# Unread full-array fp32 products among the first chunk's attention maxima

**Trace summary.** One profiled execution on the slowest core, in us unless ns is written; L12 is line 12 of the kernel. 1 busy time (PEld: TensorE's weight loads), 2 busy tenths in 40 slices (PEclk: granted clock), 3 DMA queues, 4 the chain that ended last, 5 costly groups with the idle time before them and its releaser, 6 DMA issues.

```text
span 1716.9 us, 23671 instructions
## 1 busy us (share of the span) xinstructions
PE 1490.0 (87%) x7938; PEld 1155.5 (67%) x7938; DVE 1159.6 (68%) x2183; ACT 670.7 (39%) x968; POOL 549.7 (32%) x484
## 2 busy tenths in 40 slices
PE   5779999677787878683579999999999999999998
PEld 4643443344554545453468888888888889999997
DVE  4654774678777777776265576767766776777875
ACT  1313455432423242333111234433443436767763
POOL 0001122000101010104577223554454436666651
PEclk8855999788888889996779999999999999999999
DMA  3310000100000000000021144455455447777774
GB/s 117 129 38 0 0 0 1 52 1 0 13 1 12 0 12 0 13 1 15 16 71 31 53 140 123 124 146 143 105 146 142 139 95 228 211 214 229 217 223 123
DMA packets 53575, 142.77 MB, mean 83 GB/s; under 512 B 19410, under 2 KB 35922, under 8 KB 48068
## 3 DMA queue, kind: packets, MB, share of 16 engines
q1 hardware_dynamic: 29332, 112.48, 18.5%
q0 software_dynamic: 24192, 29.64, 9.7%
HBM read 118.47 MB, written 26.25 MB: 84 GB/s over the span
## 4 chain that ended last, share of the span: by engine, by line
PE 43%; issue 22%; DVE 14%; POOL 11%; ACT 5%; DMA 3%; SPq 1%; DVEq 0%; ACTq 0%; POOLq 0%
POOL acc L679 5%; PE ps L1721 5%; PE ps L1643 5%; PE ps L1683 4%; PE ps L335 4%; PE ps L337 4%; PE ps L336 4%; PE ps L1607 3%; PE ps L1698 3%; POOL x_rows_g L665 3%; DMA tabs_n<-table 2%; PE ps L1535 2%; PE ps L1593 2%; PE ps L1866 1%; PE ps L1867 1%
## 5 line engine op out<-in xcount | busy, mean ns | idle before, releaser
L335 PE MATMUL ps<-u_hi,w_hi 128*128 128x256 f32 (+2 forms) x968 | 337.2, 348 | 15.4 <-DVE prod_t L1456 8.2
L336 PE MATMUL ps<-u_lo,w_hi 128*128 128x256 f32 (+2 forms) x968 | 331.9, 343 | 0.0
L337 PE MATMUL ps<-u_hi,w_lo 128*128 128x256 f32 (+2 forms) x968 | 331.9, 343 | 0.0
L679 POOL DMA_INDIRECT acc<-e_rows,scatter_ids x110 | 195.7, 1779 | 296.4 <-ACT e_rows L917 194.6
L335 PEld LDWEIGHTS ps<-u_hi,w_hi 128*128 128x128 f32 x968 | 183.5, 190 | 40.5 <-DVE prod_t L1456 8.7
L337 PEld LDWEIGHTS ps<-u_hi,w_lo 128*128 128x128 f32 x968 | 184.1, 190 | 23.0
L1456 DVE TENSOR_TENSOR prod_t<-act_t,ps 128x512 f32<-128x512 f32 x138 | 94.7, 686 | 155.2 <-ACT act_t L895 154.8
L336 PEld LDWEIGHTS ps<-u_lo,w_hi 128*128 128x128 f32 x968 | 183.7, 190 | 21.2
L895 ACT ACTIVATE act_t<-ps 128x512 f32<-128x512 f32 x138 | 82.0, 595 | 270.0 <-PE ps L337 270.0
L1866 PE MATMUL ps<-w,hid_hi 128*128 128x256 f32 x552 | 154.3, 285 | 0.0
L1867 PE MATMUL ps<-w,hid_hi 128*128 128x256 f32 x552 | 153.3, 283 | 0.0
(11 more groups left out here) (287 smaller groups left out, 2945.0 us busy)
## 6 DMA issues: line engine op xcount, KB each, us to landing
raw_w<-e_w SPq DMA_DIRECT2D x39, 1416.0 KB, 6.1
raw_w<-e_w SPq DMA_DIRECT2D x39, 768.0 KB, 5.6
xT<-x_cols SPq DMA_DIRECT2D x6, 512.0 KB, 5.9
h<-x_rows SPq DMA_DIRECT2D x6, 512.0 KB, 6.6
u_dram<-x SPq DMA_DIRECT2D x6, 512.0 KB, 2.6
acc<-h SPq DMA_DIRECT2D x6, 512.0 KB, 2.7
out<-acc SPq DMA_DIRECT2D x5, 512.0 KB, 7.3
x_rows_g<-u_dram,gather_ids POOLq DMA_INDIRECT x110, 3.1
```

Of the source, the lines that this page charges most:

```text
L335: nc.tensor.matmul(outp, st_hi, mv_hi, start=start, stop=False)
L336: nc.tensor.matmul(outp, st_hi, mv_lo, start=False, stop=False)
L337: return nc.tensor.matmul(outp, st_lo, mv_hi, start=False, stop=stop)
L679: nc.gpsimd.indirect_dma_start(acc, bass.IndirectOffsetOnAxis(ap=scatter_ids[:, n:n + 1], axis=0), e_rows[:, t, :], None, compute_op=ALU.a ...
```

**Starting point.**

- median of three runs: 1716.77 us (1716.47 to 1717.98)
- profiled execution, its own time: 1718.8 us
- profiled execution, span: 1716.9 us
- TensorE matmuls busy: 1490.0 us (87%)
- VectorE busy: 1159.6 us (68%)
- ScalarE busy: 670.7 us (39%)
- GpSimd busy: 549.7 us (32%)
- mean granted TensorE clock: 0.911
- first chunk's maxima (24 matmuls): start at 106.59 us, 14.29 us busy
- first scores of the second pass: start at 124.18 us

**Task.**

```python
def _L0_attn_ref(embeddings, Wq, bq, Wk, bk, Wv, bv):
    x = embeddings.reshape(b * t, c)
    q = x @ Wq.T + bq
    k = x @ Wk.T + bk
    v = x @ Wv.T + bv
    scale = jnp.asarray(c, dtype=x.dtype) ** 0.5
    att = jax.nn.softmax(q @ k.T / scale, axis=-1)
    y = (att @ v).reshape(b, t, -1)
    return jnp.tile(y, (1, 1, HEADS))
```

**Change tried.** After each of the last twelve of the first chunk's 24 maxima, TensorE forms one more product of 128 rows, 128 weight columns and 128 moving columns in fp32. One of 512 moving columns follows before the transposes of the negated maxima, and one of 256 before the wait for their copies. All write bank 4, which nothing reads until the attention's own first product overwrites it. Their operands, the identity and the vectors, have been in place since the start.

```diff
             pe.wait_ge(s["qst_ready"], 1)
+            def whole_array(bank, n):
+                M(ps[:, bank, 0:n], ident[:, :], vec_sb[:, 0:2, :].rearrange("p a d -> p (a d)")[:, 0:n], start=True, stop=True)
+
             for n in range(3 * MAXG):
                 for_maxima(0, n)
+                if n >= 3 * MAXG // 2:
+                    whole_array(4, P)
+            whole_array(4, CW)
             transpose_maxima(0)
+            whole_array(4, 2 * P)
             pe.wait_ge(s["qmax_ready"], 1)
             scores(0, 0)
             attention(pe, attend)
```

**Estimate beforehand.** The prediction took TensorE at its lower clock, 1.2 GHz, as setting the pace where the change acts. 1716.8 - 17.5 gain + 3.5 cost = 1702.8 us, put at 1704 for a later rise, range 1699 to 1715.

**Effect.** The kernel now needs 0.97% less time.

The kernel takes 1699.84 us (median of five executions, 1698.44 to 1701.2) where the kernel before took 1716.47 us beside it (1715.32 to 1717.98): a ratio of 0.9903, 95% interval 0.9891 to 0.9915, or 16.6 us less. The profiled execution has a span of 1699.4 us after 1716.9, and a mean granted clock of 0.929 after 0.911.

A forecast was written before the change was run, and what follows sets the result against it.

The forecast's parts named there:

- the fourteen full products would lift the clock some 40 us earlier: First attention chunk: unread full products in TensorE's queue raise its clock near 120 to 126 us instead of about 166 us.
- the two products in the waits: Products of 512 and 256 columns before the first scores: counted as overrunning their waits by about 1 us together.
- products filling 32 columns are thin like those of 66 rows: First attention chunk: what ran at 0.50 clock was called thin, both products of 66 rows and products filling 32 columns.
- The gain, 17.5 us: First scores to transposes at 189.09 us: 64.9 us becomes 47.5 at full clock, saving about 17.5 us.
- The cost, 3.5 us: First chunk's maxima and waits: twelve products cost 4 us at low clock, two overrun about 1 us; taken as 3.5.
- TensorE sets the pace where the change acts: First attention chunk: TensorE was claimed to set the pace, at its lower clock of 1.2 GHz until about 166 us.
- the 0.93 of the prediction: Among the maxima at low clock: 0.43 us for a maximum's product, about 0.5 for a full product of 128 columns.
- The sum: Whole kernel: 1716.8 - 17.5 + 3.5 = 1702.8 us, then 1704 us allowing for a later rise.
- a late rise: Clock rising somewhat later than hoped in the first chunk: costs half of each microsecond of delay, bringing 1702.8 to 1704 us.
- The way to the other side: Mixed thin and full products leave the clock low, all 5 us of cost stay, 1722 us; slower was given 0.18.

**Why the prediction was right in its size, and where its steps missed.**

The main cause: in the kernel before, TensorE worked through the first chunk of the attention at 1.2 GHz, until about 166 us, though busy without a gap from 126 us; now it works through it at 2.4 GHz. From the first scores to the output transposes in the second chunk took 64.91 us and takes 45.99 us. That is 18.9 us against 0.7 us of cost before the first scores, and 16.6 us less in the median (1716.47 to 1699.84). Once up, the clock stood at 1.00 up to 276 us, over the chunk's own products, the same that left it at 0.50 for 40 us before.

**That the fourteen full products would lift the clock some 40 us earlier, near 120 to 126 us: right, though the moment came earlier.** It rose at about 117.4 us, 49 us earlier than before (166.4). The control is the run with the same fourteen products on 66 rows, each pair as long and TensorE without a gap: it took 1719.4 us, with the rise at about 170.7 us. The Trainium skill, in TensorE: Matmul & The Clock Gate, Part 1, What's actually happening, says that "the default state is throttled, and activity releases the throttle", and lets the gate follow how busy TensorE has been. The traces agree that work releases it; they differ in that busy time alone did not, for 40 us in the kernel before.

**That the two products in the waits enter the sum only as a cost, about 1 us together: wrong, and this is the step that missed.** They cost nothing that shows (0.83 and 0.24 us of idle time are left in the two waits), and they carry the gain. With the twelve alone the clock rose at 115 us and fell back at about 121.8 us, behind two waits of 1.68 and 0.67 us, and the kernel took 1717.5 us, as before. With the two alone, four of five executions took 1698 to 1700 us. Without the smaller one, of 256 columns, five of ten executions took 1698 to 1701 us and the other five 1718 to 1721 us. And with 66 rows in those two alone, at the same idle times, the kernel took 1718.7 us. The prediction asked when the clock would rise and never whether it would stay up through the two waits and into the chunk. That it did stay up was luck for the prediction: the two products that kept it up were in the change, but the prediction counted them as a price only.

**That products filling 32 columns are thin like those of 66 rows: not so as it was put.** With 128 rows and 32 columns in all fourteen the clock rose at about 130.8 us, just before the first scores, and the kernel took 1705.1 us; the first scores came 7.6 us later than after the change, since a maximum with such a product takes 1.29 us in place of 0.85. With 66 rows and 128 columns it did not rise early at all. Nor was all that ran at 0.50 thin: sixteen records of 128 rows, 128 weight columns and 48 moving ones, 97.55 to 101.20 us in the kernel before, did too, after an idle time of 1.11 us. The trace of before fits a difference between the two kinds, but does not prove it: the attention's own steps with maxima, in which 66-row products take most of the time, left the clock at 0.50, and it rose some 9 us after the chunk's last maxima (at 157.5 us), when the value products of 128 rows and 32 columns had a larger share.

**The gain, 17.5 us: right in mechanism, 1.4 low.** It was 18.9 us. The stretch from the first scores to the output transposes in the second chunk was put at one chunk of 26.8 us and 20.5 us of the next, and these, 47.3 us, were taken as 47.5. It took 45.99 us: one chunk and 19.2 us, so the part of the second chunk was put too long; no row was given for it.

**The cost, 3.5 us: mis-sized by 2.8.** It was 0.7 us (17.59 us from first maximum to first scores before, 18.30 after). That TensorE sets the pace where the change acts holds for the chunk's steps; among the maxima, where twelve of the products were put, VectorE did, with 14.4 us on the chain that ended last. A pair of a maximum and its full product takes 0.85 us at 1.2 GHz and not the 0.93 of the prediction, which took the product's share from a mean over both clock levels; only about half of the twelve ran at that level, and from there on VectorE's 0.60 us a maximum set the pace. So VectorE's stretch of maxima became 1.13 us longer (14.43 to 15.56). Behind it 0.42 us came back, as the four transposes took 0.60 us at 2.4 GHz in place of 1.01, and the 1 us for the two products in the waits did not arise.

**The sum.** 18.9 - 0.7 = 18.2 us would give 1698.3 us from 1716.5; measured were 1699.8. In the profiled pair 2.1 us were given back behind the attention. The sum of the forecast, 1702.8 us, was rounded up to 1704 for a late rise; there was none, and the time lies near the low end of the range.

**The way to the other side, 1722 us with no lift: it exists, a little cheaper.** With all fourteen on 66 rows the kernel took 1719.4 us, where the kernel before took 1717.1 beside it, so that the unread products cost 2.3 us in place of 5. With the two alone on 66 rows it took 1718.7 us, against 1716.9.

What stays open: how much the twelve add to the two. Four good executions of five without them and five of five with them don't tell these apart. Nor is it settled how much the product of 256 columns adds, with five good executions of ten against five of five. And no trace was taken of a good execution with the two alone, so when the clock rises there is not known.

**What to carry to other kernels.**

Where TensorE is busy and still has a granted clock of 0.50, look at the rows its products use, and at every wait of about a microsecond ahead of the stretch that pays: here two unread products of 128 rows in two such waits (1.68 and 0.67 us) were worth 17 us of 1717 in four executions of five, and twelve before the waits nothing by themselves. Filler has to go on up to the moment when the useful work begins. Among the maxima it cost nothing at 2.4 GHz, where VectorE set the pace, and 0.25 us a pair at 1.2 GHz, where TensorE did. Look at every execution and not only at the median, since a clock that is only just held shows as two groups of times, here 20 us apart. And ask of a clock not only when it rises but what keeps it up until the useful work runs.

**What the runs showed of the hardware.**

- The clock was kept at 1.2 GHz over 40 us of unbroken work in the kernel before. With the added products, which begin at 112.67 us, it was at 2.4 GHz from 117.4 us to 276 us, where the attention's last products begin.
- What didn't lift the clock in 40 us did not bring it down either: the first chunk's own products ran at 0.50 before and at 1.00 after, where the clock was up and stayed up as they began. It did fall 0.4 us into them where the waits ahead were empty or held products of 66 rows.
- Rows and columns didn't count alike among the added products: with 128 rows by 32 columns in all fourteen the clock rose at 130.8 us, and with 66 rows by 128 columns it did not rise before 170.7 us. The two are not alike in time, as a pair took 1.29 us in the one and 0.86 us in the other.
- The same kernel can go either way: five executions in ten, or one in five, at equal code. The Trainium skill, in TensorE: Matmul & The Clock Gate, Part 1, calls the moment of the rise run-variable. Two groups of times from one kernel are in line with that; what set them apart, no trace here shows, since of the one with five executions in ten only a short one was profiled.
- A product with 32 weight columns was dearer than one with 128 between the same maxima: 1.29 us against 0.85 us a pair at 1.2 GHz. The cause is open.
